# A graph attention kernel with accumulators opened and closed by column, a score ring of 19 pairs, and masks ahead of maxima

### Which function is being tuned?

```python
def layer_0(h, adj):                      # N_NEIGHS = 16
    _, idx = top_k(adj.astype(float32), 16)
    hidden = h + sum(h[idx], axis=1) / 16
    return relu(hidden @ W1 + b1) @ W2 + b2

def layer_1(h, adj):
    q, k, v = h @ Wq.T, h @ Wk.T, h @ Wv.T
    mask = adj.T
    scores = where(mask, q @ k.T, -1e30)
    attn = where(mask, softmax(scores, axis=1), 0.0)
    return attn @ v

h = relu(layernorm(x));  x = x + layer_0(h, adj)
h = relu(layernorm(x));  x = x + layer_1(h, adj)
```

### Which lines change?

The accumulators: in the first and the last pair of a block the matmuls go column by column (a column is 128 queries, one bank) instead of tile by tile; each of the first three columns signals when it is complete, ScalarE copies each column with its sum in one instruction of its own, and the next block's first matmul in a bank waits for that column's copy alone. At the end VectorE normalizes each column when it is complete, and SyncE stores it alone. The first scores go to banks 2 and 3 and no longer wait for the last hidden activations; the second pair then waits for the copies of the first. The ring has 19 pairs instead of 18. In the second query block the masks of the third and fourth pair are added ahead of the maxima of the second and third, and the flip of that block's second mask moves ahead of the block.

```diff
@@ -43,7 +43,7 @@
 NEG = -1e30
 FLOOR = -1e29
 STEPS = 2 * NB
-RING = STEPS + 2
+RING = STEPS + 3
 LAG = STEPS + 3
 NP = 4
 LN = 4
@@ -199,9 +199,8 @@
         col_max = carve([BLK], F32, 4)
         diag_max = carve([E, P], F32, 4)
         x1_in = carve([E, D], F32, 4)
-        out_sb = carve([E, D], F32, 4)
+        out_sb = carve([E, D + 1], F32, 4)
         max_col = carve([E], F32, 4)
-        den_raw = carve([E], F32, 4)
         den = carve([E], F32, 4)
         rden = carve([E], F32, 4)
 
@@ -244,8 +243,15 @@
         diag_ready, max_spread, shifted, exp_done, p_ready = (sem(s) for s in (
             "diag_ready", "max_spread", "shifted", "exp_done", "p_ready"))
         flipped, pv_done, drained, out_ready = sem("flipped"), sem("pv_done"), sem("drained"), sem("out_ready")
+        column_done = sem("column_done")
 
         block = ctx.enter_context(nc.Block())
+
+        def score_bank(i, g, u):
+
+            if i is 0 and g > 0:
+                return (2 * g + u) % 4
+            return 2 + u if i is 0 else u
 
 
 
@@ -317,7 +323,7 @@
 
             def store_out(i):
                 sp.wait_ge(out_ready, i + 1)
-                sp.dma_start(out_v[i], out_sb).then_inc(out_stored, 16)
+                sp.dma_start(out_v[i], out_sb[:, :, 0:D]).then_inc(out_stored, 16)
 
             for b in range(1, NB):
                 if b < NB - 1:
@@ -341,8 +347,10 @@
                 load_x1(i - 1)
             store_out(NB - 2)
             load_x1(NB - 1)
-            store_out(NB - 1)
-            sp.wait_ge(out_stored, 16 * NB)
+            for e in range(E):
+                sp.wait_ge(out_ready, NB + e)
+                sp.dma_start(out_v[NB - 1, :, e, :], out_sb[:, e, 0:D]).then_inc(out_stored, 16)
+            sp.wait_ge(out_stored, 16 * (NB - 1 + E))
             sp.wait_ge(x1_stored, 16 * NB)
             sp.wait_ge(q_stored, 16 * NB)
 
@@ -736,11 +744,11 @@
                 if r % 2 == 0:
                     m = i * NB + jb
                     dve.wait_ge(flipped, m + 1)
-                if not (i is 0 or i is 1 and isinstance(g, int) and g < 2):
+                if not (i is 0 or i is 1 and isinstance(g, int) and g < RING - STEPS):
                     dve.wait_ge(exp_done, n - RING + 1)
                 for u in range(2):
                     dve.wait_ge(qk_done, 2 * n + u + 1)
-                    bank = (2 * g + u) % 4 if i is 0 else u
+                    bank = score_bank(i, g, u)
                     nc.vector.scalar_tensor_tensor(
                         ring_tile[:, n % RING * 2 + u, :], no_edge[:, jb % NMASK, 2 * (r % 2) + u], NEG,
                         sc[:, bank, :], ALU.mult, ALU.add).then_inc(copied, 1)
@@ -779,13 +787,13 @@
                 nc.vector.tensor_tensor(place, place, mc.unsqueeze(1).to_broadcast([P, 2, BLK]),
                                         ALU.subtract).then_inc(shifted, 1)
 
-            def invert(sums):
-                order.mark(nc.vector.tensor_scalar(den, sums, 1e-30, None, ALU.max))
+            def invert(sums, e0=0, e1=E):
+                order.mark(nc.vector.tensor_scalar(den[:, e0:e1], sums, 1e-30, None, ALU.max))
                 order.wait()
-                order.mark(nc.vector.reciprocal(rden, den))
+                order.mark(nc.vector.reciprocal(rden[:, e0:e1], den[:, e0:e1]))
 
             def normalize(e, values):
-                return nc.vector.scalar_tensor_tensor(out_sb[:, e, :], values[:, e, 0:D], rden[:, e:e + 1],
+                return nc.vector.scalar_tensor_tensor(out_sb[:, e, 0:D], values[:, e, 0:D], rden[:, e:e + 1],
                                                       x1_in[:, e, :], ALU.mult, ALU.add)
 
             def step(i, g, jb, r, scores=True, probs=True, finishes=False):
@@ -799,17 +807,21 @@
                             add_mask(i, 1, jb, 1)
                         dve.wait_ge(max_spread, i)
                         shift(i, g)
+                        if i is 1:
+                            add_mask(i, 2, 1, 2)
                     return
+                if i is 1 and g is 2:
+                    add_mask(i, 3, 1, 3)
                 if probs:
                     shift(i, g)
                 if scores:
-                    if not (i is 1 and g is 1):
+                    if not (i is 1 and isinstance(g, int) and 1 <= g <= 3):
                         add_mask(i, g, jb, r)
                     running_max(i, g)
                 if finishes:
                     if g == E:
-                        dve.wait_ge(drained, i - 1)
-                        invert(den_raw)
+                        dve.wait_ge(drained, (i - 1) * E)
+                        invert(out_sb[:, :, D])
                         dve.wait_ge(x1_loaded, 16 * (i - 1))
                         order.wait()
                     done = normalize(g - E, out_sb)
@@ -847,13 +859,15 @@
             with dve.Fori(2, NB) as i, order.loop(i, 2, NB, 4):
                 query_block(i, True, True, True)
             query_block(NB, False, True, True)
-            dve.wait_ge(pv_done, NB * STEPS)
-            invert(acc[:, :, D])
             dve.wait_ge(x1_loaded, 16 * NB)
-            order.wait()
             for e in range(E):
-                done = normalize(e, acc)
-            done.then_inc(out_ready, 1)
+                if e < E - 1:
+                    dve.wait_ge(column_done, (NB - 1) * (E - 1) + e + 1)
+                else:
+                    dve.wait_ge(pv_done, NB * STEPS)
+                invert(acc[:, e, D:D + 1], e, e + 1)
+                order.wait()
+                normalize(e, acc).then_inc(out_ready, 1)
 
         @block.scalar
         def _(act):
@@ -1155,6 +1169,7 @@
             flip_mask(0, 7)
             load_mask(0, 9)
             flip_mask(0, 8)
+            flip_mask(0, 9)
 
 
             def probs(i, g, slot):
@@ -1172,14 +1187,17 @@
             def masks(i, jb, loads, more):
                 if loads and (more or jb + 2 < NB):
                     load_mask(i, jb + 2)
-                if loads and (more or jb + 1 < NB):
+                if loads and (more or jb + 1 < NB) and not (i is 1 and jb == 0):
                     flip_mask(i, jb + 1)
 
             def drain(i):
-                act.wait_ge(pv_done, (i + 1) * STEPS)
                 act.wait_ge(x1_loaded, 16 * (i + 1))
-                nc.scalar.copy(out_sb, acc[:, :, 0:D])
-                nc.scalar.copy(den_raw, acc[:, :, D]).then_inc(drained, 1)
+                for e in range(E):
+                    if e < E - 1:
+                        act.wait_ge(column_done, i * (E - 1) + e + 1)
+                    else:
+                        act.wait_ge(pv_done, (i + 1) * STEPS)
+                    nc.scalar.copy(out_sb[:, e, :], acc[:, e, 0:D + 1]).then_inc(drained, 1)
 
             def query_block(i, loads=True, more=True):
 
@@ -1407,7 +1425,7 @@
 
                 for u in range(2):
                     tile = 2 * g + u
-                    bank = tile % 4 if i is 0 else u
+                    bank = score_bank(i, g, u)
 
                     if i is 1 and g is 0:
                         pe.wait_ge(copied, 2 * STEPS - 3 + u)
@@ -1415,8 +1433,8 @@
                         pe.wait_ge(copied, i * STEPS * 2 + tile - 1)
                     elif tile >= 4:
                         pe.wait_ge(copied, tile - 3)
-                    elif tile == 0:
-                        pe.wait_ge(hid_lo, NB)
+                    elif tile >= 2:
+                        pe.wait_ge(copied, tile - 1)
                     n = 0
                     for s, w in terms:
                         for d in range(DC):
@@ -1425,20 +1443,26 @@
                             n += 1
                     last.then_inc(qk_done, 1)
 
-            def attend(m, g, slot):
+            def attend(m, g, slot, emptied=None):
 
                 pe.wait_ge(p_ready, m + 1)
-                for u in range(2):
-                    tile = 2 * g + u
-                    first = g is 0 and u == 0
-                    final = g is STEPS - 1 and u == 1
-                    for e in range(E):
+                opens, closes = g is 0, g is STEPS - 1
+                by_column = [(u, e) for e in range(E) for u in range(2)]
+                by_tile = [(u, e) for u in range(2) for e in range(E)]
+                for u, e in by_column if opens or closes else by_tile:
+                        tile = 2 * g + u
+                        first = opens and u == 0
+                        final = closes and u == 1
+                        if first and emptied is not None:
+                            pe.wait_ge(drained, emptied + e + 1)
                         hi = p_hi[:, slot, u, e * P:(e + 1) * P]
                         lo = p_lo[:, slot, u, e * P:(e + 1) * P]
                         nc.tensor.matmul(acc[:, e, 0:D + 1], hi, v_hi[:, tile, 0:D + 1], start=first, stop=False)
                         nc.tensor.matmul(acc[:, e, 0:D], hi, v_lo[:, tile, :], start=False, stop=False)
```

(8 more changed lines are left out.)

### What does the profiler show before the change?

The page is one execution under the profiler, slowest core; times in us unless marked ns, Lnnn a source line. Parts: engine busy times, 40 slices in busy tenths (PEclk is TensorE's granted clock), DMA queues, the critical chain, the costliest instruction groups (busy, mean ns, idle before and its releaser), DMA issues.

```text
span 1132.9 us, 19847 instructions
## 1 busy us (share of the span) xinstructions
PE 1083.2 (96%) x6997; PEld 673.4 (59%) x6997; DVE 888.8 (78%) x989; ACT 684.8 (60%) x719; POOL 374.6 (33%) x188
## 2 busy tenths in 40 slices
PE   7789789999999999989999999999999999999988
PEld 2245355646556555456666666666666666666677
DVE  6869598887974328898788888888888888889870
ACT  6977577887785443375465465465465466466373
POOL 0011022330321110054345345345345345344474
PEclk9889999999999999999999999999999999999999
DMA  9412424244231121210012002002002002002010
GB/s 333 163 60 90 149 75 167 94 148 168 78 109 38 57 93 47 84 38 19 25 32 75 20 30 80 19 28 83 19 28 83 19 28 83 19 28 65 1 38 19
DMA packets 66650, 80.14 MB, mean 71 GB/s; under 512 B 4016, under 2 KB 50480, under 8 KB 66608
## 3 DMA queue, kind: packets, MB, share of 16 engines
q1 hardware_dynamic: 26816, 50.74, 13.2%
q10 hardware_dynamic: 39792, 28.84, 7.8%
HBM read 66.98 MB, written 12.58 MB: 70 GB/s over the span
## 4 chain that ended last, share of the span: by engine, by line
issue 66%; POOL 23%; PE 5%; ACT 3%; DVE 2%; POOLq 1%; DMA 0%; DVEq 0%; ACTq 0%
POOL region L394 18%; POOL region L382 3%; POOL region L379 2%; PE ps L1438 1%; PE ps L1440 1%; PE ps L1439 1%; ACT region L888 1%; ACT v_lo L872 1%; PE ps L1210 1%; PE ps L1215 0%; DVE region L423 0%; PE ps L1213 0%; DVE region L490 0%; ACT region L877 0%; POOLq L393 0%
## 5 line engine op out<-in xcount | busy, mean ns | idle before, releaser
L394 POOL TENSOR_TENSOR region<-region 128x1024 f16<-128x1024 f32 x128 | 294.6, 2302 | 399.7 <-ACT region L1170 399.6
L1169 ACT ACTIVATE region<-region 128x1024 f16 (+1 forms) x128 | 135.2, 1056 | 289.9 <-DVE region L779 280.2
L1438 PE MATMUL ps<-v_hi,region 128*128 (+1 forms) x1024 | 280.8, 274 | 4.4 <-ACT region L1182 4.4
L1440 PE MATMUL ps<-v_hi,region 128*128 (+1 forms) x1024 | 280.3, 274 | 0.0
L1439 PE MATMUL ps<-v_lo,region 128*128 (+1 forms) x1024 | 279.6, 273 | 0.0
L1423 PE MATMUL ps<-region,kT_hi 128*128 (+1 forms) x1024 | 262.8, 379 | 6.4 <-DVE region L744 4.2
L1275 PE MATMUL ps<-region 128*128 128x512 fp8e4 (+4 forms) x1216 | 232.7, 351 | 10.8 <-DVE region L490 8.5
L744 DVE SCALAR_TENSOR_TENSOR region<-region,ps 128x512 f32 (+2 forms) x256 | 168.6, 681 | 55.7 <-PE ps L1423 52.3
L757 DVE TENSOR_TENSOR region<-region 128x1024 f32<-128x1024 f32 x112 | 179.0, 1598 | 18.7 <-DVE region L744 13.4
L1275 PEld LDWEIGHTS ps<-region 128*128 128x128 f16 x1216 | 111.5, 99 | 122.6 <-DVE region L490 9.9
L1423 PEld LDWEIGHTS ps<-region,kT_hi 128*128 (+1 forms) x1024 | 99.9, 98 | 108.5 <-issue 9.0
(11 more groups left out here) (118 smaller groups left out, 1031.2 us busy)
## 6 DMA issues: line engine op xcount, KB each, us to landing
region<-in_adj_cols SPq DMA_DIRECT2D x64, 256.0 KB, 4.7
region<-in_adj ACTq DMA_DIRECT2D x64, 256.0 KB, 2.6
region<-in_adj SPq DMA_DIRECT2D x28, 512.0 KB, 3.3
x_scratch<-region ACTq DMA_DIRECT2D x8, 512.0 KB, 2.8
q_scratch<-region ACTq DMA_DIRECT2D x8, 512.0 KB, 3.7
region<-q_scratch SPq DMA_DIRECT2D x8, 512.0 KB, 4.2
region<-x_scratch SPq DMA_DIRECT2D x8, 512.0 KB, 3.3
out<-region SPq DMA_DIRECT2D x8, 512.0 KB, 3.0
```

Source lines behind the costliest of these rows:

```text
L394: nc.gpsimd.tensor_tensor(p_lo[:, slot], p_f[:, slot % 2], p_hi[:, slot], ALU.subtract).then_inc(p_ready, 1)
L1169: nc.scalar.activation(p_hi[:, slot], place, ACT.Exp)
L1438: nc.tensor.matmul(acc[:, e, 0:D + 1], hi, v_hi[:, tile, 0:D + 1], start=first, stop=False)
L1440: last = nc.tensor.matmul(acc[:, e, 0:D + 1], lo, v_hi[:, tile, 0:D + 1], start=False, stop=final)
```

### How long did it take before?

| | us |
|---|---|
| median of 3 runs | 1135.36 |
| lowest to highest | 1134.48 to 1135.82 |
| the profiled execution's own time | 1134.69 |
| its span in the profile | 1132.9 |
| TensorE busy | 1083.2 (96% of the span) |
| VectorE busy | 888.8 (78%) |
| ScalarE busy | 684.8 (60%) |
| GpSimd busy | 374.6 (33%) |

### What was expected?

TensorE, busy for 96% of the span, was taken to bound the kernel from the first scores to the end. Four terms, 0.4 (first scores), 2.0 (second block), 1.6 (accumulators) and 2.2 (tail), sum to 6.2 us: 1129.2 us, range 1126.4 to 1132.2.

### Faster or slower?

Run time stayed within half a per cent, down by 0.3%.

The changed kernel takes 1132.38 us (median of 15 runs, 1129.04 to 1132.96), the kernel before 1134.97 us (15 runs) beside it. The ratio is 0.997 with a 95% interval of 0.9961 to 0.9978: a gain of 3.4 us (2.5 to 4.4) where 6.2 us were forecast; the two medians alone differ by 2.6 us. The profiled execution took 1129.9 us, its span is 1128.1 us.

The account below looks back on a forecast made before the run.

Parts of the forecast that it names:

- First scores in free banks: First scores: free banks remove TensorE's 2.0 us wait for the last hidden activations; v_lo still limits the up projection; 0.4 us kept.
- Second query block: Second query block: masks ahead let scores run through, freeing 2.8 us; VectorE's later maxima take some back; 2.0 us kept.
- Five drains of 0.2 us each: Accumulators, third block's spread to the last block's: TensorE's five short waits, 0.2 us each, should vanish; 1.0 us.
- Last drain: Accumulators, before the last block: TensorE waits 3.4 us for ScalarE's late copy; copying a single column frees it 0.6 us sooner.
- End: After the last matmul: one column and 128 KB left save 1.2 us of VectorE and 1.0 us of the store; 2.2 us.
- The rival that the probabilities hold TensorE in the second block: Rival in the shorter-maximum experiment: wait moves to the probabilities, stretch within 0.5 us of 645.5, ratio 0.997; no chance given.

### Why the prediction held in direction and was nearly twice too large

The forecast was 1129.2 us, a gain of 6.2 us from four terms; measured was a ratio of 0.997 (0.9961 to 0.9978), 3.4 us. The median, 1132.38 us, lies just above the stated range (1126.4 to 1132.2); 0.997 of the 1135.36 us that the forecast started from is 1132.0, just inside. The main cause of the gain is the end of the kernel, worth 2.06 us of the 3.1 that the traces account for; the main cause of the shortfall is that VectorE took back what the change freed for TensorE inside the query blocks: 3.0 us were forecast there and 0.1 us came.

- *First scores in free banks, 0.4 us forecast.* Right: 0.33 us. The wait of 2.0 us for the hidden activations turned into 1.7 us for v_lo, because the next matmuls wait for a later result of the same engine.
- *Second query block, 2.0 us forecast, 0.22 measured.* The first half of the step was right: with the masks ahead the probabilities are first used 2.8 us sooner. What failed is the sentence that VectorE's maxima "will take some back", priced from their mean of 1.6 us. At that place the maximum took 3.13 us, and TensorE waited 2.44 us for the mask behind it. A mean over 112 instructions was used for one that stands in a worst place; in the kernel before, too, these maxima took from 1.22 to 3.15 us, half of them 1.23 or less. With the second block put back as before, that stretch took 80.50 us, with it changed 80.28.
- *Five drains of 0.2 us each, 1.0 us forecast, nothing measured.* The waits for the copies did vanish, but TensorE ran into VectorE some 30 us after each drain: in the pairs of keys beside which VectorE normalizes the last block's output, VectorE needs 5.94 us a pair and TensorE 5.22. It did so before the change already, with a wait of some 0.16 us for a mask; now the wait is 0.53 us. Counted from start to start of the matmuls, a block lost about 0.37 us to the copy and 0.31 to the mask before, and 0.69 to the mask alone after. A block took 85.62 us before and 85.63 after; with the accumulators drained at once again, 85.6. The step took VectorE's slack over the span (78% busy) for slack in those pairs.
- *Last drain, 0.6 us forecast.* Right: 0.62 us, kept because no scores and no masks follow.
- *End, 2.2 us forecast.* Right in the sum, 2.06 us, with two sizes off that offset each other: VectorE gave 0.82 us, not 1.2, because a column takes VectorE 0.78 us and TensorE 0.66, so that VectorE is still busy with the third for 0.4 us when it could take up the fourth, and the smaller store gave 1.24, not 1.0. With the end put back alone it took 5.79 us again from the last matmul, as before.

Why VectorE is slow there: an instruction of it with both inputs in SBUF (maximum, normalization) stands while a GpSimd instruction is under way. The same normalization takes 0.48 us beside an idle GpSimd and 2.35 beside a busy one; cut to 8 of 256 features it took 2.09, and a maximum cut to 16 elements 2.09, both to GpSimd's end. VectorE's subtraction (1.21 us) and masks (1.27 us the two), which read one input from PSUM, keep their times beside a busy GpSimd. With GpSimd's instruction cut into two halves and no work left out, the normalization took 1.38 us, TensorE's waits for masks disappeared, and the kernel took 1124.65 us, a ratio of 0.9894 (0.9878 to 0.991) to the kernel before; the traces show 4.9 us over the changed kernel.

The Trainium skill has this rule on its page "SBUF — State Buffer", section "Who interferes with whom": a VectorE instruction with two SBUF inputs and a GpSimd instruction that reads SBUF share a port pair, and the one that comes second blocks fully rather than sharing. This case's traces agree: 0.48 against 2.35 us for one and the same instruction.

The rival that the probabilities hold TensorE in the second block falls too: with the fourth maximum over 8 queries its wait for the mask dropped by 1.06 us and the stretch by 1.04. The probabilities do hold TensorE at the start of that block, but for 0.47 us only; with GpSimd in halves it is 1.60 us, because the first low part is ready 1.1 us later, its second half taking 2.14 us instead of 1.16 behind a VectorE maximum.

### What carries over to other kernels?

A wait that is removed is worth something only if the engine that is next to be waited for has slack right there; price that engine by the instructions of that place, not by its share of the span or a mean. What is saved at the end of a kernel, with nothing behind it, stays saved. Where VectorE's instructions with two SBUF inputs run beside long GpSimd instructions, cutting the latter into shorter ones can bring more than reordering either: here 4.9 us in the traces, against 3.1 for the whole change.

### What did the runs show of the hardware?

That VectorE stands behind GpSimd, told above, was not expected at this size. Nor was this: TensorE's clock falls from 2.4 to 1.2 GHz for a moment in the middle of the kernel. A window of 10 us in the last block, after the wait of 2.8 us for the drain, shows a mean granted clock of 0.83 in the changed kernel (first fence), and 0.50, the lower level, from 1082 to 1085 us; with the end put back there is no fall after the same wait (second), but one earlier in that run, after the wait of 2.4 us for a mask in the second block.

```profile
1080.00:1090.00 10.00, 9.37 (x71) 7.72 (x72) 8.52 (x10) 7.21 (x11) 6.68 (x5) 0.83 0.01 2
```

```profile
1080.00:1090.00 10.00, 7.24 (x67) 6.20 (x65) 6.88 (x8) 8.62 (x13) 8.86 (x5) 1.00 0.01 2
```

The last block, from its spread to the last matmul, takes 52.80 us with the fall and 51.14 without. These 1.7 us are half the effect looked for here, and the code of the last block up to that matmul is the same; stretches are to be compared only with the granted clock beside them.
